# A graph layer's last a tiles moved behind the loop, its last tiles regrouped, and more rows loaded one by one

### Which function is being tuned?

```python
# x (6250, 256) float32; src, dst (100000,) with dst sorted
theta_x = (x[dst] - x[src]) @ theta_w.T + theta_b
phi_x = x[src] @ phi_w.T + phi_b
e = relu(theta_x + phi_x)
out = segment_max(e, dst, num_segments=6250)
out = where(isfinite(out), out, 0.0)
y = layernorm(x + out)              # over the 256 columns, eps 1e-5
```

### What was edited?

The a tiles leave the loop. Their inputs are now loaded in 13 transfers during the last groups; their matmuls run behind the loop (the first tile's ahead of it), into PSUM banks that the maxima no longer need, up to three groups of tiles ahead of VectorE. The bias is split into three bfloat16 parts and added by one more matmul of each tile, so VectorE reads a straight from PSUM when it adds the maxima. The last four tiles are one group instead of three, and VectorE normalises two of them. The last maxima are transposed and scanned in two halves with a wait each. The products go at 2.02 a group. Nine steps instead of seven come as rows by SyncE, five rows a group instead of four, and seven instead of five by ScalarE, four a group instead of three.

```diff
--- before.py
+++ after.py
@@ -23,18 +23,17 @@
 HOT = 6
-DIRECT_GROUPS = (35, 69, 98, 130, 162, 194, 226)
+DIRECT_GROUPS = (29, 54, 81, 105, 130, 157, 182, 207, 234)
 DIRECT_SLOTS = 3
-ROWS_A_GROUP = 4
+ROWS_A_GROUP = 5
 LOADED = 32
-ACT_GROUPS = (47, 91, 133, 175, 221)
-ACT_ROWS = 3
+ACT_GROUPS = (37, 67, 101, 133, 163, 195, 227)
+ACT_ROWS = 4
 ACT_LOADED = 16
 PRODUCTS = 10
 HEAD = 10
-PACE = ((400, 2.12),)
+PACE = ((400, 2.02),)
 APART = 4
-A_ROUND = 2
 
...
@@ -106,8 +105,7 @@
     EDGES_AT, ENDS_AT = 7 + 4 * NT, 11 + 4 * NT
-    A_FROM = LAST_HOT[-1] + 5
-    A_AT = {A_FROM + i: list(range(A_ROUND * i, min(A_ROUND * (i + 1), NT))) for i in range(-(-NT // A_ROUND))}
+    XT_FROM = LAST_HOT[-1] + 3
     X_TILES = 4
...
@@ -143,15 +141,18 @@
     TAIL = [(NT - 1, 1, SLOTS - 2)]
-    TAIL += [(4 * i, 4, 4 * (i % 4)) for i in range((NT - 1) // 4 - 1)]
-    TAIL += [(NT - 5, 2, 12), (NT - 3, 1, 14), (NT - 2, 1, 15)]
+    TAIL += [(4 * i, 4, 4 * (i % 4)) for i in range((NT - 1) // 4)]
+    assert (NT - 1) % 4 == 0
     LAST_USER = []
...
                              default=None))
+    XT_AT = {XT_FROM + j: j for j in range(len(TAIL))}
+    A_PLACE = [4 * ((2 - j) % 3) for j in range(len(TAIL))]
+    assert max(XT_AT) < NG
     NORMALISED = [sum(n for _, n, _ in TAIL[:j + 1]) for j in range(len(TAIL))]
 
-    ON_ACT = {j: slot + n - 1 for j, (_, n, slot) in enumerate(TAIL) if n == 4}
+    ON_ACT = {j: slot + n - 1 for j, (_, n, slot) in enumerate(TAIL[:-1]) if n == 4}
     BY_ACT = [sum(i <= j for i in ON_ACT) for j in range(len(TAIL))]
...
@@ -181,14 +182,14 @@
         split = shared[:].bitcast(BF16).rearrange("p (s t d) -> p s t d", s=SPLITS, d=D)
-        a_sb = shared[:, 0:NT * D].rearrange("p (t d) -> p t d", d=D)
-        xt_late = shared[:, NT * D:(NT + 2 * CHUNK) * D].rearrange("p (j k n) -> p j k n", k=KC, n=P)
-        assert (NT + 2 * CHUNK) * D <= NT * D * SPLITS // 2
+        summed = shared[:, 0:NT * D].rearrange("p (t d) -> p t d", d=D)
+        xt_late = shared[:, 0:NT * D].rearrange("p (t k n) -> p t k n", k=KC, n=P)
         work = sb("work", [P, 4 * D + max(4 * D, HOT * AT_ONCE * P // 2)])
...
         hot = work[:, 4 * D:4 * D + HOT * AT_ONCE * P // 2].bitcast(BF16).rearrange("p (i e) -> p i e", i=HOT)
-        assert KC * AT_ONCE * P <= 4 * D
+        high, middle, bias_parts, ones_b = hot[:, 0, 0:D], hot[:, 1, 0:D], hot[:, 2, 0:D], hot[:, 3, 0:P]
+        assert KC * AT_ONCE * P <= 4 * D and D <= AT_ONCE * P and HOT >= 4
         batch = sb("batch", [P, AT_ONCE * (D + 2 * P)])
...
@@ -266,14 +267,18 @@
 
-        acc = ps("acc", [P, ROUND, D])
+        banks_6 = ps("banks_6", [P, 2 * ROUND, D])
+        acc = banks_6[:, 0:ROUND, :]
         ps_rows = ps("ps_rows", [P, 2, D])
         ps_t, ps_b = ps_rows[:, 0:1, :], ps_rows[:, 1:2, :]
-        ps_a = [ps(f"ps_a{i}", [P, 2, D]) for i in range(3)]
+        ps_a = [banks_6[:, ROUND + 2 * i:ROUND + 2 * i + 2, :] for i in range(3)]
         ps_d = ps("ps_d", [P, 2, D])
...
         late_acc = ps_d[:, 0, :]
+        last_maxima = [ps_t[:, 0, 0:P], banks_6[:, 6, 0:P]]
+        carries = banks_6[:, 10, :]
+        assert KC == 2 and D == 2 * P
         assert HALF <= 2 * D - NT
...
@@ -417,20 +422,15 @@
 
-            def load_tile(t):
-                if t >= 2 * CHUNK:
-                    sp.wait_ge(s_amm, t - 2 * CHUNK + 1)
-                sp.dma_start(late_flat[:, t % (2 * CHUNK)],
-                             xt[t].rearrange("p k n -> p (k n)")).then_inc(s_at[t % (2 * CHUNK)], 16)
-
             for g in range(NG):
...
                     load_sources(SOURCES_AT[g])
-                if g == A_FROM - 2:
+                if g in XT_AT:
+                    t, n, _ = TAIL[XT_AT[g]]
                     sp.wait_ge(s_hotused, PRODUCTS * NT)
-                    for t in range(2 * CHUNK):
-                        load_tile(t)
+                    sp.dma_start(summed[:, t:t + n, :],
+                                 xt[t:t + n].rearrange("t p k n -> p t (k n)")).then_inc(s_at[XT_AT[g]], 16)
                 n, slot = STOP[g] - START[g], g % HELD * GROUP
...
@@ -445,20 +445,20 @@
                     sp.dma_start(x_sb[:, i * X_TILES:(i + 1) * X_TILES, :], by_load[i]).then_inc(s_x, 16)
-                if g - 1 in A_AT:
-                    for t in A_AT[g - 1]:
-                        if t + 2 * CHUNK < NT:
-                            load_tile(t + 2 * CHUNK)
 
             out_tiles = out[0:(NT - 1) * P].rearrange("(t p) d -> p t d", p=P)
             for j, (t, n, slot) in enumerate(TAIL):
-                sp.wait_ge(s_norm, NORMALISED[j])
+                if j == len(TAIL) - 1:
+                    sp.wait_ge(s_last, 2)
+                    sp.dma_start(out_tiles[:, t + 2:t + 4, :], hist[:, slot + 2:slot + 4, :]).then_inc(s_out[j], 16)
+                    n = 2
+                sp.wait_ge(s_norm, NORMALISED[j] - 2 * (j == len(TAIL) - 1))
                 if t == NT - 1:
...
             for j in range(len(TAIL)):
-                sp.wait_ge(s_out[j], 16)
+                sp.wait_ge(s_out[j], 16 + 16 * (j == len(TAIL) - 1))
 
...
@@ -621,7 +621,7 @@
                 act.wait_ge(s_scale, j + 1)
-                for i in range(slot, slot + n):
+                for i in range(slot, slot + n - 2 * (j == len(TAIL) - 1)):
                     nc.scalar.activation(hist[:, i, :], hist[:, i, :], ACT.Identity, scale=rstd[:, i:i + 1],
...
@@ -639,10 +639,12 @@
                     act.wait_ge(s_actvar, at)
+                if j == len(TAIL) - 1:
+                    normalise(j - 1)
                 act.wait_ge(s_var, j + 1)
                 nc.scalar.activation(sd[:, these], meanvar[:, these, 1], ACT.Sqrt,
                                      bias=eps[:, 0:1]).then_inc(s_sd, 1)
-                if j:
+                if 0 < j < len(TAIL) - 1:
                     normalise(j - 1)
...
@@ -735,28 +737,36 @@
                               stop=True).then_inc(s_former, 1)
-                for t in A_AT.get(g, []):
-                    pe.wait_ge(s_at[t % (2 * CHUNK)], 16 * (t // (2 * CHUNK) + 1))
-                    if t == 0:
-                        pe.wait_ge(s_far, 2 * PRODUCTS)
-                    if t >= 2:
-                        pe.wait_ge(s_aev, t - 1)
+
+            def a_tiles(j):
+                t0, n, _ = TAIL[j]
+                pe.wait_ge(s_at[j], 16)
+                if j >= 3:
+                    pe.wait_ge(s_taken, j - 2)
+                for i in range(n):
+                    to = banks_6[:, A_PLACE[j] + i, :]
+                    pe.matmul(to, ones_b, bias_parts, start=True, stop=False)
                     for k in range(KC):
-                        mm = pe.matmul(ps_a[t % 2][:, 0, :], xt_late[:, t % (2 * CHUNK), k, :], theta_sb[:, k, :],
-                                       start=(k == 0), stop=(k == KC - 1))
+                        mm = pe.matmul(to, xt_late[:, t0 + i, k, :], theta_sb[:, k, :], start=False, stop=(k == KC - 1))
                     mm.then_inc(s_amm, 1)
 
+            pe.wait_ge(s_parts, 8)
+            pe.wait_ge(s_far, 2 * PRODUCTS)
+            a_tiles(0)
             pe.wait_ge(s_cbe, EARLY)
...
             for k in range(KC):
-                mm = pe.transpose(ps_t[:, 0, k * P:(k + 1) * P], hist[:, end_slot, k * P:(k + 1) * P], ident[:])
-            mm.then_inc(s_lastt, 1)
-
-            pe.wait_ge(s_scan, KC)
+                pe.transpose(last_maxima[k], hist[:, end_slot, k * P:(k + 1) * P], ident[:]).then_inc(s_lastt, 1)
+
             for k in range(KC):
-                mm = pe.transpose(ps_b[:, 0, k * P:(k + 1) * P], scanned[:, k, 0:P], ident[:])
+                pe.wait_ge(s_scan, k + 1)
+                mm = pe.transpose(carries[:, k * P:(k + 1) * P], scanned[:, k, 0:P], ident[:])
             mm.then_inc(s_carry, 1)
+
+            pe.wait_ge(s_copied, COPIED // 2)
+            for j in range(1, len(TAIL)):
+                a_tiles(j)
 
...
@@ -965,18 +975,28 @@
                     nc.vector.memset(fix[:], -FLT_MAX).then_inc(s_cleared, 1)
+                if g == XT_FROM:
+                    dve.wait_ge(s_hotused, PRODUCTS * NT)
+                    nc.vector.memset(ones_b, 1.0).then_inc(s_parts, 1)
+                    nc.vector.memset(bias_parts, 0.0).then_inc(s_parts, 1)
+                    nc.vector.tensor_copy(high, bias[:]).then_inc(s_parts, 1)
+                    dve.wait_ge(s_parts, 3)
+                    nc.vector.tensor_copy(bias_parts[0:1, :], high[0:1, :]).then_inc(s_parts, 1)
+                    nc.vector.scalar_tensor_tensor(bias[:], high, -1.0, bias[:], ALU.mult, ALU.add).then_inc(s_parts, 1)
+                    dve.wait_ge(s_parts, 5)
+                    nc.vector.tensor_copy(middle, bias[:]).then_inc(s_parts, 1)
+                    dve.wait_ge(s_parts, 6)
+                    nc.vector.tensor_copy(bias_parts[32:33, :], middle[32:33, :]).then_inc(s_parts, 1)
+                    nc.vector.scalar_tensor_tensor(bias_parts[64:65, :], middle[64:65, :], -1.0, bias[64:65, :], ALU.mult,
```

(30 more changed lines are left out.)

### What does the profiler show before the change?

One profiled execution on the slowest core, in us unless ns is written; L12 is line 12 of the kernel. 1 busy time (PEld: TensorE's weight loads), 2 busy tenths in 40 slices (PEclk: granted clock), 3 DMA queues, 4 the chain that ended last, 5 costly groups with the idle time before them and its releaser, 6 DMA issues.

```text
span 1391.6 us, 18234 instructions
## 1 busy us (share of the span) xinstructions
PE 948.7 (68%) x3875; PEld 465.6 (33%) x3875; DVE 688.5 (49%) x1805; ACT 419.6 (30%) x935; POOL 749.9 (54%) x788
## 2 busy tenths in 40 slices
PE   5275877868897887687777886887778773754000
PEld 4162333423343333233333343443334232532000
DVE  4163444644454445454544553654454443646658
ACT  2170223323233223233223332332232122212236
POOL 7706555645555555465545564555456655654571
PEclk9587998998998999898889899999889895766555
DMA  7464444555454555454455555554555557765353
GB/s 238 141 213 127 132 159 159 182 171 182 158 180 165 180 172 190 163 181 163 157 203 172 164 173 181 166 184 150 191 168 173 173 189 245 256 216 182 125 157 131
DMA packets 117748, 243.95 MB, mean 175 GB/s; under 512 B 20241, under 2 KB 58982, under 8 KB 117638
## 3 DMA queue, kind: packets, MB, share of 16 engines
q1 hardware_dynamic: 78244, 138.69, 27.7%
q0 software_dynamic: 37488, 102.39, 25.6%
q10 hardware_dynamic: 1906, 1.72, 0.4%
HBM read 127.30 MB, written 115.45 MB: 174 GB/s over the span
## 4 chain that ended last, share of the span: by engine, by line
issue 25%; SPq 18%; PE 16%; another core or an unknown queue 15%; DVE 10%; ACTq 8%; ACT 4%; DMA 3%; POOL 1%; DVEq 0%; POOLq 0%
SPq L407 14%; PE ps_a L683 9%; ACTq L572 6%; DVE acc L917 4%; PE ps_a L745 3%; SPq L439 2%; ACT hist L590 2%; SPq L404 2%; PE acc L661 2%; ACTq L569 1%; DVE work L865 1%; POOL rows L514 1%; DMA runmax<-hist 1%; PE ps_a L661 1%
## 5 line engine op out<-in xcount | busy, mean ns | idle before, releaser
L488 POOL DMA_INDIRECT rows<-b_table,idx x679 | 645.6, 951 | 561.9 <-DVE acc L917 335.5
L683 PE MATMUL ps_a<-work,shared 128*128 128x512 bf16 x2940 | 745.8, 409 | 193.3 <-issue 101.4
L683 PEld LDWEIGHTS ps_a<-work,shared 128*128 128x128 bf16 x2940 | 300.2, 104 | 601.6 <-issue 221.5
L917 DVE SCALAR_TENSOR_TENSOR acc<-acc,reset,rows 128x256 f32<-128x256 f32 x674 | 330.6, 491 | 239.8 <-ACT hist L590 139.7
L590 ACT COPY hist<-acc 128x512 f32<-128x512 f32 x389 | 220.5, 592 | 325.6 <-DVE acc L917 148.7
L865 DVE TENSOR_SCALAR work<-batch,node 128x512 bf16<-128x512 int16 x490 | 159.5, 365 | 164.0 <-remote 115.4
L745 PE MATMUL ps_a<-theta_sb,shared 128*128 128x256 f32 x196 | 70.0, 515 | 45.0 <-issue 36.3
L579 ACT COPY early<-ps_rows 128x256 f32<-128x256 f32 x51 | 19.1, 375 | 219.1 <-remote 188.3
L598 ACT ACTIVATE ps_d<-ps_d,part_up 128x391 f32<-128x391 f32 x98 | 55.1, 562 | 87.0 <-issue 85.2
L745 PEld LDWEIGHTS ps_a<-theta_sb,shared 128*128 128x128 f32 x196 | 47.0, 257 | 67.7 <-issue 55.3
L514 POOL DMA_INDIRECT rows<-runmax,end_row x49 | 51.2, 1044 | 19.4 <-issue 14.3
(11 more groups left out here) (133 smaller groups left out, 477.9 us busy)
## 6 DMA issues: line engine op xcount, KB each, us to landing
runmax<-hist SPq DMA_DIRECT2D x260, 384.0 KB
direct<-b_table SPq DMA_DIRECT2D x896, 1.0 KB
rows<-b_table,idx POOLq DMA_INDIRECT x679
b_table<-rows SPq DMA_DIRECT2D x7, 896.0 KB
shared<-in_xt SPq DMA_DIRECT2D x49, 128.0 KB
early<-in_x SPq DMA_DIRECT2D x12, 512.0 KB
out<-hist SPq DMA_DIRECT2D x11, 512.0 KB, 2.9
late_max<-b_table ACTq DMA_DIRECT2D x256, 1.0 KB
```

The lines of the kernel that those rows point to most:

```text
L488: pool.indirect_dma_start(out=rows[:, PLACE[k], :], out_offset=None, in_=b_table, in_offset=bass.IndirectOffsetOnAxis(ap=idx[:, k:k + 1], ...
L683: mm = pe.matmul(ps_a[banks(b)[k]][:].rearrange("p j d -> p (j d)"), split[:, part, t, k * P:(k + 1) * P], hot[:, i % HOT, :], start=(t == ...
L917: nc.vector.scalar_tensor_tensor(new, former, reset[:, k:k + 1], row_at(k), ALU.min, ALU.max).then_inc(s_fold, 1)
```

### How long did it take before?

| | |
|---|---|
| time, median of 3 runs | 1391.5 us (1386.76 to 1395.23) |
| profiled execution, its own time | 1393.41 us |
| its span | 1391.6 us |
| mean granted TensorE clock | 0.832 |
| TensorE matmuls busy | 948.7 us (68%) |
| VectorE busy | 688.5 us (49%) |
| ScalarE busy | 419.6 us (30%) |
| GpSimd busy | 749.9 us (54%) |
| mean DMA rate | 175 GB/s |

### What was predicted before the run?

Products and transfer-issue stalls were taken to bound the long stretch, gathers the groups behind it. From 1391.5 us: minus 21 (pace), minus 5 (gathers), plus 10 (rows), minus 2 (end) gave 1373.5, predicted as 1374 us; range 1330 to 1430 us.

### Did it help?

New time over old: 1.0572, so slower.

The changed kernel takes 1473.27 us as the median of ten runs (1464.62 to 1479.96), the kernel before 1393.14 us as the median of ten (1383.85 to 1402.3). The ratio is 1.0572, with a 95% interval of 1.0535 to 1.0609: some 80 us slower. A ratio compares fast runs alone and can differ by a few tenths of a per cent from the quotient of the two medians. The profiled execution took 1463.04 us, its span is 1461.2 us.

The account below looks back on a forecast made before the run.

Parts of the forecast that it names:

- What bounds the long stretch: Groups beside the one-hot products: TensorE's six matmuls a product and stalls in issuing transfers set the time, some 4.6 us a group.
- Most row transfers hide, 10 us for the 512 added: Row transfers by SyncE and ScalarE: most of the 512 added hide, so they cost only 10 us.
- The slower pace of the products would give 21 us: Loop: eleven more groups lie beside the products; half of 43 us is gained, 21 us, as products hold it only in part.
- Four gathers fewer, 5 us: GpSimd's gathers: four fewer at 1.25 us each save 5 us.
- The last stage, 2 us less: Tail behind the loop: TensorE stays three groups ahead of VectorE, and the merged end saves some 2 us.
- the 2 us a tile at the low clock: Tail: TensorE makes a tile in about 2.04 us at the low clock, half that at the high one.
- The way to the other side: Row transfers not hidden: ScalarE and SyncE held in issue, maxima copies late; 120 us at worst, likelier 1430 us; slower 0.34.

### Why was the prediction wrong?

The prediction was 1374 us, a little faster; the change made the kernel 5.7% slower. The main cause is that SyncE's instruction stream sets the time of the long stretch (from about 110 us to the last of SyncE's rows), and the change gave it 256 more rows of three instructions each: two that work on registers, then the transfer. With SyncE's rows alone put back to seven steps at four a group the kernel took 1388.31 us (0.9973 of the kernel before); with ScalarE's alone put back it took 1460.82 us (1.0477); with both put back 1394.26 us (1.0002).

**What bounds the long stretch: the step that failed.** The prediction put the long stretch down to TensorE's products together with stalls in issuing transfers; TensorE is the busiest engine of the page (68%). But SyncE's queue waited for only 26.0 us of 1040 us (110 to 1150 us) in the kernel before, and with the rows of both engines put back the slower pace of the products changed nothing (ratio 1.0002). An engine that only issues has no busy time in the page; its limit is seen in the absence of waits. The chain of waits on the page before pointed there: SyncE's row line, L407, has the largest share of all lines.

```profile
SPq L407 14%; PE ps_a L683 9%; ACTq L572 6%; DVE acc L917 4%; PE ps_a L745 3%; SPq L439 2%; ACT hist L590 2%; SPq L404 2%; PE acc L661 2%; ACTq L569 1%; DVE work L865 1%; POOL rows L514 1%; DMA runmax<-hist 1%; PE ps_a L661 1%
```

**Most row transfers hide, 10 us for the 512 added: the term that was mis-sized.** It measured some 80 us in the end, and 107.0 us up to SyncE's last row. The rows come in two speeds. The timeline of the changed kernel, SyncE's queue (start, length, what):

```profile
710.91 1.97 SPq L412 DMA_DIRECT2D direct<-b_table  x5
713.16 0.12 SPq L439 DMA_DIRECT2D runmax<-hist  x1
713.94 8.34 SPq L412 DMA_DIRECT2D direct<-b_table  x5
722.33 0.36 SPq L439 DMA_DIRECT2D runmax<-hist  x1
722.88 1.96 SPq L412 DMA_DIRECT2D direct<-b_table  x5
```

Of the 8.34 us, 2.57 us are a load of the next 32 row numbers into registers (`713.95 2.57 SPq L409` in the chain of waits). At the fast speed a row is 1.97 / 5 = 0.39 us. In a stream without slack 256 rows then cost 256 x 0.39 = 101 us, against 107.0 us by which SyncE's last row came later (1259.1 against 1152.1 us); eight more loads of row numbers (some 10 us by the sum of their durations) and seven more groups' stores lie in the same stretch, which makes a little more than was measured, so this is an account and not an identity. The fast price fits, because the added instructions fell where SyncE is fast: counted in the two traces from the first row to the last, SyncE has 784 more (3743 against 2959), of which 561 start while GpSimd issues no gather, 235 during the first three gathers of a run, while the later part of the runs has 12 fewer. Some 43 us were given back behind the last row, in good part because 30 groups and not 37 were left to be gathered. The prediction had read both speeds from the trace before (8.53 and 1.52 us for four rows) and then assumed that the rows hide behind something. The same number on ScalarE did hide: its stream is not the one that is last.

**The slow speed.** It comes in the longer runs of GpSimd's gathers, one each 1.25 us, and not at their start. The run around 717 us has seven gathers, of which these are the first, the fifth and the last:

```profile
711.83 1.06 POOL L488 DMA_INDIRECT rows<-b_table,idx  x1 [6.27 <-DVE banks L927]
...
717.05 0.95 POOL L488 DMA_INDIRECT rows<-b_table,idx  x1 [0.30 <-issue]
...
719.55 0.95 POOL L488 DMA_INDIRECT rows<-b_table,idx  x1 [0.30 <-issue]
```

The chain of waits shows SyncE's pieces there. They are fast up to 717.04 us, then 0.7 us each, and 1.5 us behind the end of the last gather 0.04 to 0.23 us again:

```profile
716.55 0.04 SPq L412
...
717.04 0.69 issue
...
719.17 0.71 issue
719.88 0.70 SPq L412
...
720.60 0.71 issue
721.31 0.70 SPq L412
722.05 0.23 SPq L412
...
722.74 0.04 SPq L412
```

Counted over SyncE's instructions up to its last row in the changed kernel, the median distance from one start to the next is 0.08 us in the first two gathers of a run and 0.71 us from the fifth on. Register instructions are held as well as transfers: the two of a row have a longest time of 1.39 us, beside medians of 0.04 and 0.03 us. That is why it matters that a row is three instructions. With fixed row addresses, which leave out the two register instructions and the loads of row numbers (and with them the right rows) and keep every transfer, the kernel took 1314.39 us (0.9443 of the kernel before); with fixed addresses in SyncE's transfers alone 0.9697 of it; in ScalarE's alone 1.0527, no gain that can be told from the 1.0572 of the change. The loads of row numbers are an estimated 36 x 2.2 = 79 us of SyncE's stream; how much of the gain is theirs and how much the register instructions' was not separated. What in the chip slows the instructions late in a run of gathers stays open too.

The Trainium skill, page "DMA: Bandwidth & Descriptors", section "Issuing engines are not separate DMA queues", says that spreading DMAs over engines saves only the sequencer time of starting them, usually small beside the DMA itself. The runs agree with the first half: 256 rows cost nothing measurable on ScalarE. As to the second, for a row of 1 KB the issue took 0.39 us, and the last row of the kernel before landed 1.47 us after its transfer started, so the issue is the smaller part; in a stream without slack it nevertheless made up the loss. The Trainium skill, page "Runtime: NRT & Kernel Launch", section "Instruction fetch mechanics", puts a load into registers over an uncached path at about 200 ns a register even in bulk; here a load of 32 row numbers from a tile in SBUF took 2.2 us in the median, 0.07 us each, and the measurement decides for such loads.

**The slower pace of the products would give 21 us: fell.** With the rows of both engines put back and the new pace kept, the last row of SyncE came at 1153.5 us, against 1152.1 us before, so relief for TensorE was worth nothing in that stretch. The steps ended 7.5 us earlier in all, in one execution of each, and the time was the same (1.0002).

**Four gathers fewer, 5 us: off the path.** GpSimd did not hold the long stretch: its waits for VectorE grew to 408.2 us, from 335.5 us in the kernel before.

**The last stage, 2 us less: wrong in sign.** It took 104.8 us against 99.6 us. TensorE did keep the 2 us a tile at the low clock (1.91 us at 1405 us, granted 0.50) and half of that at the high one (1.03 us, granted 1.00 from 1366 to 1380 us), as forecast. But from 1380.5 to 1404.2 us its matmuls came 1.4 to 2.8 us apart, and VectorE waited for an a tile. Gathers ran unbroken beside it from 1363.4 to 1400.3 us, yet beside the first fourteen of them TensorE had made its tiles in 1.03 us; why it slowed only then stays open. The timeline of the changed kernel:

```profile
1378.71 1.03 PE L750 MATMUL banks<-theta_sb,shared 128*128 128x256 f32 x4
...
1383.83 0.37 PE L748 MATMUL banks<-work 128*128 128x256 bf16 x1 [1.75 <-issue]
1386.63 0.58 PE L750 MATMUL banks<-theta_sb,shared 128*128 128x256 f32 x1 [2.43 <-issue]
1388.06 0.59 PE L750 MATMUL banks<-theta_sb,shared 128*128 128x256 f32 x1 [0.85 <-issue]
...
1404.37 1.22 DVE L1041 SCALAR_TENSOR_TENSOR shared<-rows,banks 128x1024 f32<-128x1024 f32 x1 [17.14 <-remote]
...
1404.98 1.91 PE L750 MATMUL banks<-theta_sb,shared 128*128 128x256 f32 x4
```

In the last stage of the kernel before, where no a tile was awaited, VectorE's longest wait behind the first four tiles' rows was 3.15 us.

**The way to the other side: right in kind, wrong in place and size.** The prediction's strongest rival said that the transfers aren't hidden and hold ScalarE and SyncE in their issue, for 1430 us, some 40 us more than before. ScalarE's part is nothing that can be measured beside SyncE's old rows, and the whole cost was some 80 us, twice what the rival gave both engines. It also placed the cost in ScalarE's late copies of the maxima, which the run with ScalarE's rows alone put back (1.0477) does not bear out.

### What carries over to other kernels?

An engine that issues DMAs and computes nothing can be the bottleneck while the table of busy times shows nothing; look at the waits of its queue, and where it has next to none, price each added instruction at its full time. Count instructions and not transfers: here an address from a register made three instructions of one, with a load of the numbers on top. Work of that kind goes to the queue that still waits for others. Before easing the engine that is busiest, check whether the stretch ends at it.

### What did the runs show of the hardware that was not expected?

In runs of GpSimd's gathers, one each 1.25 us, SyncE's instructions, those on registers too, started about 0.70 us apart from about the fifth gather on, where they took 0.03 to 0.23 us otherwise; ScalarE's row transfers were seen 0.70 us apart as well. Four rows took 8.53 us and not 1.52 us in the kernel before, and the slow speed lasted 1.5 to 2.1 us beyond the last gather's end. TensorE's matmuls were slow for 24 us of the last stage, one each 1.4 to 2.8 us, where four of them took 1.91 us at the low clock right behind; yet they had gone undisturbed beside the first fourteen gathers of the same run, so a run of gathers alone does not explain it. With fixed row addresses the kernel ran 5.6% faster than the kernel before, although it issued more transfers of the same size.
